# Message stage of a four-layer graph network: the shift and the weighting of each half-batch are dealt anew among VectorE, GpSimd and ScalarE

**Profiler page.** How to read it: one execution, slowest core, us unless ns; L and a number is a source line. 1 busy time by engine, 2 the same in 40 slices (tenths; PEclk the granted TensorE clock), 3 DMA queues, 4 the chain that set the end, 5 groups by cost and what they waited for, 6 DMA issues and landing times. The chain is left out here.

```text
span 11163.1 us, 116195 instructions
## 1 busy us (share of the span) xinstructions
PE 4261.3 (38%) x19462; PEld 2988.9 (27%) x19463; DVE 3426.4 (31%) x7386; ACT 3212.3 (29%) x7261; POOL 8106.9 (73%) x8241
## 2 busy tenths in 40 slices
PE   1222232342222233233333433334363333343687
PEld 0111111221111112111111333333353333333576
DVE  4000001210001112000001422222245677777898
ACT  3333333343333334333333300000030111111465
POOL 4777777657777775777777677777757777777676
PEclk5555555665555555555555555555675555555899
DMA  4333333233333333333333222222215555555443
GB/s 104 81 81 81 81 81 81 76 89 81 81 81 81 81 81 102 81 81 81 81 81 81 59 54 54 54 54 54 54 49 151 158 159 162 164 166 168 149 167 133
DMA packets 702694, 1070.02 MB, mean 96 GB/s; under 512 B 164740, under 2 KB 547065, under 8 KB 675209
## 3 DMA queue, kind: packets, MB, share of 16 engines
q0 software_dynamic: 323616, 664.87, 23.3%
q10 hardware_dynamic: 247712, 225.10, 6.2%
q1 hardware_dynamic: 130793, 174.77, 4.9%
HBM read 904.67 MB, written 161.05 MB: 95 GB/s over the span
## 5 line engine op out<-in xcount | busy, mean ns | idle before, releaser
L460 POOL DMA_INDIRECT big<-table_parts,tile_cols x4596 | 4348.2, 946 | 1562.7 <-issue 1400.2
L645 PE MATMUL psum<-big 128*128 x4992 | 1725.8, 504 | 3995.2 <-SPq L472 3340.9
L645 PEld LDWEIGHTS psum<-big 128*128 128x128 bf16 x4992 | 664.8, 140 | 4793.9 <-issue 2608.8
L460 POOL DMA_INDIRECT big<-ptable,tile_cols x1563 | 1506.2, 964 | 497.1 <-issue 476.0
L460 POOL DMA_INDIRECT big<-table,tile_cols x1532 | 1453.2, 949 | 469.4 <-issue 466.9
L602 ACT ACTIVATE big<-big,ones 128x2048 bf16<-128x2048 bf16 x312 | 624.4, 2001 | 3574.0 <-PE psum L645 2381.8
L595 ACT ACTIVATE big<-iota_col,dl_tab 128x128 bf16<-128x128 f32 x4992 | 1490.6, 386 | 32.3 <-PEq L772 11.9
L1663 PE MATMUL psum<-acc,big 128*128 x3328 | 781.8, 418 | 1218.2 <-DVE big L1640 1205.9
L624 DVE TENSOR_REDUCE acc<-psum 128x128 f32<-128x384 f32 (+1 forms) x196 | 109.6, 559 | 3559.8 <-PE psum L645 1776.4
L718 PE MATMUL psum<-big 128*128 x3328 | 746.5, 416 | 1164.4 <-SPq L472 640.7
L1663 PEld LDWEIGHTS psum<-acc,big 128*128 128x128 f32 x3328 | 699.8, 315 | 1300.1 <-issue 1299.9
(11 more groups left out here) (302 smaller groups left out, 4267.8 us busy)
## 6 DMA issues: line engine op xcount, KB each, us to landing
big<-table_parts SPq DMA_DIRECT2D x11904, 0.8 KB
big<-dl_rows ACTq DMA_DIRECT2D x104, 1024.0 KB
zrows<-big ACTq DMA_DIRECT2D x104, 1024.0 KB, 5.4
big<-zrows SPq DMA_DIRECT2D x104, 1024.0 KB, 4.9
big<-table_parts,tile_cols POOLq DMA_INDIRECT x4596
big<-table SPq DMA_DIRECT2D x3968, 0.5 KB
table_parts<-big SPq DMA_DIRECT2D x42, 672.0 KB, 3.5
big<-ptable,tile_cols POOLq DMA_INDIRECT x1563
```

The lines of the kernel that those rows point to most:

```text
L460: pool.indirect_dma_start(out=slots[:, t % (groups * GT), 0:width], out_offset=None, in_=tab, in_offset=bass.IndirectOffsetOnAxis(ap=idx_t ...
L645: last = nc.tensor.matmul(held, m, rows_t, start=False, stop=False, skip_group_check=True)
```

**Timings so far.**

| what | value |
| --- | --- |
| time, median of 3 runs | 11187.77 us (11186.42 to 11189.15) |
| time of the profiled execution | 11164.96 us |
| its span | 11163.1 us |
| message stage, first work to last copy | about 10427 to 11092 us of the span |
| 10700 to 10800 us: VectorE busy | 98.67 us of 100 |
| 10700 to 10800 us: TensorE (matmul) busy | 87.86 us of 100 |
| 10700 to 10800 us: GpSimd busy | 76.89 us of 100 |
| 10700 to 10800 us: ScalarE busy | 67.73 us of 100 |
| granted TensorE clock, 10700 to 10800 us | 1.00 |
| GpSimd: weighting 16 items (L1801) / shifting 4 (L1796) / weight column (L1802) | 3615 / 1189 / 212 ns |

**Task.**

```python
def _L3_gnn_ref(x, weight, src, dst, Wf, bf, f_gamma, f_beta, Wg, bg, g_gamma, g_beta, n_gamma, n_beta):
    hihj = jnp.concatenate([x[src], x[dst]], axis=-1)
    exp_e = jnp.exp(_silu(_bn(hihj @ Wf + bf, f_gamma, f_beta)))
    we = weight[src] * exp_e
    sum_w_exp = jax.ops.segment_sum(we, dst, num_segments=N)
    a = we / sum_w_exp[dst]
    z = jnp.einsum('ed,hdk->ehk', hihj, Wg) + bg
    z = _silu(_bn(z, g_gamma, g_beta))
    msg = (a[:, :, None] * z).reshape(E, -1)
    h = jax.ops.segment_sum(msg, dst, num_segments=N)
    out = _bn(h, n_gamma, n_beta) + x
    return out
```

**Patch.** VectorE shifts 9 items instead of 12, and GpSimd 7 instead of 4. GpSimd weighs 13 items instead of 16. ScalarE weighs the last 3, each by one multiplication of a 128x128 tile by a column of 128 weights, in the turn of its loop that follows the SiLU of the same q. TensorE waits for one semaphore more. In other places of the program some semaphores are merged, with the numbers waited for adjusted; no work changes there.

```diff
-        BY_VECTOR = 12
+        BY_VECTOR, BY_SCALAR = 9, 3
+        PLAIN = HALF - BY_SCALAR
+        s_lightened = sem("msg_weighted_by_scalar")
...
                 def weigh(q):
                     pool.wait_ge(s_msg, q + 1)
                     m = msg[q % MSGS]
-                    nc.gpsimd.tensor_tensor(m[:, :, 0:F], m[:, :, 0:F], over_f(weights_of(q), HALF), ALU.mult)
+                    nc.gpsimd.tensor_tensor(m[:, 0:PLAIN, 0:F], m[:, 0:PLAIN, 0:F], over_f(weights_of(q)[:, 0:PLAIN], PLAIN), ALU.mult)
                     nc.gpsimd.tensor_copy(m[:, :, F], weights_of(q)).then_inc(s_weighted, 1)
...
+                def weigh(q):
+                    act.wait_ge(s_msg, q + 1)
+                    for u in range(PLAIN, HALF):
+                        m = msg[q % MSGS][:, u, 0:F]
+                        last = nc.scalar.mul(m, m, weights_of(q)[:, u:u + 1])
+                    last.then_inc(s_lightened, 1)
+
                 silu(0)
                 silu(1)
-                done = 2
+                weigh(0)
+                done, weighed = 2, 1
                 for c in range(M_STEPS):
                     if c % 6 == 0:
                         steps = step_values(act, c)
+                    if weighed < done:
+                        weigh(weighed)
+                        weighed += 1
                     act.wait_ge(s_prod, items0 + M_GROUP * (c + 1))
...
                     pe.wait_ge(s_weighted, q + 1)
+                    pe.wait_ge(s_lightened, q + 1)
                     pe.wait_ge(s_onehot, oh0 + q + 1)
```

More of the change, by code:

```diff
@@ L1261, in gnn_kernel @@
         s_root, s_h, s_pos, s_tot, s_ewin = (sem(n) for n in (
-            "l1_root", "l1_h", "l1_positive", "l1_total", "l1_weight_parts"))
+            "root_taken", "l1_h", "l1_positive", "l1_total", "l1_weight_parts"))
         h_out = [ring_flat[:, k * CC:(k + 1) * CC] for k in range(4)]
@@ L1354, in gnn_kernel @@
             "l2_transposed", "l2_kept", "l2_linear", "l2_x", "l2_degrees"))
-        s_root = sem("l2_degree_root")
         y, squares, y_t = buffers[0:2], buffers[4:6], buffers[8:10]
@@ L1376, in _ @@
                 step(nc.vector.tensor_scalar(deg, acc[:, 0:NW, F], 1.0, TINY, ALU.add, ALU.max))
-                dve.wait_ge(s_root, 1)
+                dve.wait_ge(s_root, 2)
                 step(nc.vector.reciprocal(dinv2[:], deg_r))
@@ L1699, in _ @@
                 act.wait_ge(s_dl, 16 * HALVES)
-        s_v, s_root, s_wide, s_exp, s_sums = (sem(n) for n in ("bn_steps", "bn_root", "bn_wide", "bn_silu_and_exp", "bn_sums"))
+        s_v, s_wide, s_exp, s_sums = (sem(n) for n in ("totals_steps", "bn_wide", "bn_silu_and_exp", "bn_sums"))
         mean, var, scale_r, shift_r = (rows[:, k, :] for k in (RT0, RT1, RT2, RT3))
@@ L1710, in gnn_kernel @@
         s_col, sq_col = (work_flat[:, NI + k:NI + k + 1] for k in range(2))
+        BN_STEPS = 17
         with nc.Block() as block:
@@ L1713, in _ @@
             def _(dve):
-                step = Steps(dve, s_v, 0, 17)
+                step = Steps(dve, s_v, 0, BN_STEPS)
                 step(nc.vector.tensor_reduce(s_col, score_tab, AX.X, ALU.add))
@@ L1723, in _ @@
                 step(nc.vector.tensor_scalar(var, var, 0.0, None, ALU.max))
-                dve.wait_ge(s_root, 1)
+                dve.wait_ge(s_root, 3)
                 step(nc.vector.reciprocal(var, var))
@@ L1882, in _ @@
                                          start=False, stop=False, skip_group_check=True).then_inc(s_prod, 1)
-        s_v, s_ones, s_h, s_gram, s_stats, s_root, s_wide, s_shift, s_shifted, s_scaled, s_out = (sem(n) for n in (
-            "end_steps", "end_ones", "end_h", "end_gram", "end_stats", "end_root", "end_wide", "end_shift", "end_x_shifted",
+        s_ones, s_h, s_gram, s_stats, s_wide, s_shift, s_shifted, s_scaled, s_out = (sem(n) for n in (
+            "end_ones", "end_h", "end_gram", "end_stats", "end_wide", "end_shift", "end_x_shifted",
             "end_scaled", "end_out"))
@@ L1902, in _ @@
             def _(dve):
-                step = Steps(dve, s_v, 0, 2)
+                step = Steps(dve, s_v, BN_STEPS, 2)
                 step(nc.vector.tensor_tensor(den, acc[:, 0:NW, F], no_edges[:], ALU.add))
@@ L1910, in _ @@
                     nc.vector.tensor_tensor(hc, hc, over_f(inv[:, c * CW:(c + 1) * CW]), ALU.mult).then_inc(s_h, 1)
-                step = Steps(dve, s_v, 2, 9)
+                step = Steps(dve, s_v, BN_STEPS + 2, 9)
                 dve.wait_ge(s_gram, 1)
@@ L1922, in _ @@
                 step(nc.vector.tensor_scalar(var, var, 0.0, None, ALU.max))
-                dve.wait_ge(s_root, 1)
+                dve.wait_ge(s_root, 4)
                 step(nc.vector.reciprocal(var, var))
@@ L1953, in _ @@
             def _(act):
-                act.wait_ge(s_v, 8)
+                act.wait_ge(s_v, BN_STEPS + 8)
                 nc.scalar.activation(var, var, ACT.Sqrt, bias=eps_ln[:]).then_inc(s_root, 1)
@@ L1964, in _ @@
                 last.then_inc(s_gram, 1)
-                pe.wait_ge(s_v, 4)
+                pe.wait_ge(s_v, BN_STEPS + 4)
                 nc.tensor.matmul(sums, ones[:], stats_in, start=True, stop=True).then_inc(s_stats, 1)
```

**Estimate beforehand.** The prediction took VectorE and ScalarE as both full in the message stage, with ScalarE setting the period after the change: 104 x (7.25 - 6.29) = +100 us, giving 11280 us, range 11225 to 11320 us.

**After the run.** Run time went up by 0.93%.

The changed kernel takes 11292.64 us (median of 6 runs, 11290.41 to 11296.85). The kernel before takes 11188.54 us over the 6 runs that now stand beside it. The ratio is 1.0093, with a 95% interval of 1.008 to 1.0106: slower by 104 us. The profiled executions agree: 11266.1 us of span against 11163.1 us, 103 us more.

The account below looks back on a forecast made before the run.

Parts of the forecast that it names:

- ScalarE is full, though it seems two thirds busy: Message stage: each ScalarE copy occupies 0.91 us, 0.48 us plus a fixed 0.43 us turnaround, so its list takes 6.14 us.
- VectorE's period could fall to about 5.75 us: Message stage: taking 3 items of shift, a quarter of 1.76 us, from VectorE could cut its 6.19 us period to this.
- GpSimd goes to roughly 5.2 us and stays off the path: Message stage: GpSimd's work per half-batch goes from 5.0 us to roughly 5.2 us and does not set the pace.
- Three multiplications add 1.0 to 1.3 us: ScalarE, each half-batch: three 128x128 multiplications, 0.40 us apart, plus waiting out the SiLU add this to its 6.14 us list.
- ScalarE then needs about 7.25 us, and the stage with it: Message stage: ScalarE needs about 7.25 us a half-batch against 6.29 us now; all follow, as TensorE cannot run far ahead.
- The sum of 100 us: Message stage, whole kernel's cost: 104 x (7.25 - 6.29) = +100 us, a little less if the multiplications lie closer.
- The way to the other side: Message stage: 0.43 us is slack, ScalarE absorbs the multiplications, 0.45 us gained a half-batch, about 11140 us; faster: chance 0.10.

**Why the prediction was right.**

The forecast was 11280 us, slower, and the changed kernel took 11292.64 us against 11188.54 us. The main cause is shown: ScalarE's list of work was already nearly full before the change, 6.14 us of a period of 6.29 us for each half-batch of 16 items, and the change gave it three multiplications more for each half-batch, 1.02 us. With those three alone moved from GpSimd to ScalarE in the kernel before, the time was 1.0091 times that of before; with them alone moved back to GpSimd in the changed kernel it was 1.0001 times; the whole change measured 1.0093. Times of single instructions below are from the traces. The copies named below are ScalarE's, of three finished item sums each from PSUM to SBUF, 5.33 for each half-batch.

- **"ScalarE is full, though it seems two thirds busy": right.** The prediction took 0.91 us for a copy, 0.48 us of execution and 0.43 us of gap, from a copy that only ScalarE's own copy before had released, and had 6.14 us for ScalarE's list beside a period of 6.29 us. In the changed kernel the wait for the copy before was moved behind the two register operations that work out the addresses: copies came 0.51 us apart, and the time fell from 1.0093 to 0.9951 of before. The 0.43 us therefore was occupied time, and it comes from a wait that stood ahead of the address work. Of the 151.8 us of register operations in the stage, 28.0 us ran during an instruction of ScalarE in the changed kernel, and 132.1 us with the wait moved. The Trainium skill, "Perfetto Trace Analysis", sections "Sequencer-only Instruction" and "DVE / Act Engine Instruction", has a rule that fits: a sequencer-only instruction waits in the sequencer itself, while an engine instruction is handed to a wait queue and leaves the sequencer free for the next one. By that rule the register work should go on during the copy before as soon as the wait is the copy's, and the trace agrees: 0.51 us from copy to copy against 0.91 us, and most of the register work lies under the instruction before.

- **"VectorE's period could fall to about 5.75 us": right as a bound, and unused.** Its shift fell from 1756 to 1354 ns, but its idle time ahead of the one-hot build rose from 5.0 us to 108.3 us, in 550 us of each trace, and what it waited for was TensorE. With ScalarE's wait moved behind the address work, the same deal of work ran at 5.77 us.

- **"GpSimd goes to roughly 5.2 us and stays off the path": right.** 1.96 + 2.97 + 0.21 = 5.14 us, and it waits 2.2 us for ScalarE in each half-batch (168.4 us over 75).

- **"Three multiplications add 1.0 to 1.3 us": 1.02 us, at the low end; the 1.11 us that the sum used was a little too much.** They took 0.39 us each and 0.30 us from one to the next, and pushed the next copy from 1.82 us to 2.84 us after the start of the SiLU, so 1.02 us. The first block of rows below shows this distance, before the change and after it. The row used for the price, an activation with two column operands, scale and bias, lay 0.40 us apart; a multiplication has only one such column. The kernel before had a nearer row in another layer, an activation of 128x128 with one column, the bias, shown in the second block: 386 ns each, and 1490.6 us for 4992 of them, so 0.30 us apart. The Trainium skill, "ScalarE: Activation LUTs", section "What ACT_TABLE_LOAD costs", puts an activation at 186 ns and 0.833 ns for each element of a row, 93 ns more for each column operand, and an overlap of 93 ns from one to the next. An estimate by that page is 386 ns and 293 ns apart, and the trace agrees with 392 and 300 ns.

```profile
10973.40 1.92 ACT L1842 ACTIVATE big<-big 128x2048 f32<-128x2048 f32 x1
10975.22 0.47 ACT L1855 COPY acc<-psum  x1
...
10801.33 1.92 ACT L1844 ACTIVATE big<-big 128x2048 f32<-128x2048 f32 x1
10803.28 0.99 ACT L1850 ACTIVATE big<-big,tile_cols 128x128 f32<-128x128 f32 x3
10804.17 0.46 ACT L1868 COPY acc<-psum  x1
```

```profile
L595 ACT ACTIVATE big<-iota_col,dl_tab 128x128 bf16<-128x128 f32 x4992 | 1490.6, 386 | 32.3 <-PEq L772 11.9 <-PEq L1275 6.3 <-PEq L1161 4.1
```

- **"ScalarE then needs about 7.25 us, and the stage with it": the period is right, 7.27 us, but that it is so close is partly luck, two small errors against each other.** ScalarE's list is 7.15 us, 0.1 us less than predicted, and on top come copies that wait for a group TensorE has not finished. Such waits were there before as well: idle time ahead of the copies beyond 0.43 us each comes to 0.16 us for each half-batch before (10500 to 11050 us: 176.4 us ahead of 378 copies, 88 half-batches) and to 0.16 us after (152.5 us, 327 copies, 75 half-batches). The prediction left them out of the sum after while it had them in the period before. So its rise of 0.96 us was 0.09 us too much for the multiplications and 0.15 us too little for the waits; the measured rise is 0.99 us, close to the 1.02 us of the multiplications alone. The sum of 100 us met 104 us all the same.

- **The way to the other side, in which ScalarE absorbs the work, did not come about,** since its condition did not hold: the gap between a copy and the next stayed 0.42 to 0.43 us at the least under the heavier load.

**What to carry to other kernels.**

Add up an engine's list from start to start, not from its busy time: a gap of the same length ahead of every instruction, also where nothing but the engine's own work before it is named as releaser, can be time spent. Here the engine with 68% of busy time was nearly as full as the one with 99%. Before work is moved to an engine that looks idle, see whether its gaps can be closed: here a wait put on the instruction itself, behind the address work, turned a loss of 0.93% into a gain of 0.49%. Here two engines were nearly full at once, and to relieve one of them brought next to nothing: VectorE's relief, with its three items given to GpSimd, measured 1.0001, ScalarE's alone 0.9988, and both together, with the three weighings moved too, 0.9951.

**What the runs showed of the hardware.**

The gap was made of little things that the busy time leaves out. This is the changed kernel's copy line (duration in ns, minimum, median and maximum, first and last start); "ACTq" is the sequencer, with two register operations for each of 554 copies:

```profile
L1868 ACTq FUSED_REGOPS  x1108: 99/140/213, 10440.3 to 11195.9; - x185
L1868 ACT COPY acc<-psum x554: 455/482/488, 10440.7 to 11196.0; - x185
```

The first of each pair takes 0.17 us and the second 0.10 us on average, so they are 0.27 us of the 0.43 us. Ahead of the copy at 10814.64 us the copy before ended at 10814.21 us, the wait's own record of 17 ns began at 10814.24 us, the register operations at 10814.30 and 10814.50 us. The other 0.16 us is thus that record and the steps of 0.03 to 0.04 us between one record and the next. Moving the wait took 0.40 us off the distance between copies (0.91 to 0.51 us), so nearly all of the gap, register work and the rest, could be overlapped with the copy before.

TensorE's clock does not explain the result: from 10500 to 10800 us the granted clock was 0.99 before and 0.97 after, both near the level of 2.4 GHz, as these rows of the windows view show (first before, then after; columns are length, busy us of PE, PEld, DVE, ACT, POOL with counts, granted clock, DMA share, GB/s).

```profile
10500.00:10800.00 300.00, 264.60 (x1783) 216.17 (x1782) 297.53 (x146) 204.16 (x302) 234.23 (x145) 0.99 0.50 169
```

```profile
10500.00:10800.00 300.00, 234.13 (x1529) 189.72 (x1530) 239.69 (x124) 215.62 (x383) 205.93 (x124) 0.97 0.42 145
```
